# Selective scan on eight cores: a reordered opening, one tap for the B and C of two batches, and the copies of each first chunk moved from VectorE to ScalarE

## The chip, the cores and the metric

The kernel runs on all 8 NeuronCores of one Trainium2 chip. Each core runs the same program on the same inputs; only the batch that it finishes alone, late in the program, differs. The time of a run is the device time, in microseconds (us), of the slowest core. An execution under the profiler gives a trace of the slowest core (here core 2), from which every row below is taken, and the span and the granted TensorE clock of each core. In the rows PE is TensorE, PEld its weight loads, DVE VectorE, ACT ScalarE, POOL GpSimd and SP SyncE.

## The reference

The program is a stack of layers on an input of 8 batches of 512 tokens with 128 features. Only the second layer, a state-space scan, is changed. With u the normalised input it computes

```
z0, x0, z, xBC, dt = split(u @ W_in.T)        # 256, 256, 256, 288 and 8 columns; z is not used below
dt  = softplus(dt + dt_bias)                  # 8 heads
A   = -exp(A_log)
xBC = silu(causal_conv4(xBC) + conv_b)        # 4 taps along the tokens, each feature by itself
x, B, C = xBC[:256], xBC[256:272], xBC[272:288]
h_t = exp(dt_t * A) * h_(t-1) + dt_t * x_t * B_t      # state of 16 for each of 8 x 32 features
y_t = C_t . h_t + D_param * x_t
y   = layernorm(y); y = sigmoid(y @ W_gate.T + b_gate) * y
out = concat(silu(z0) * x0, y) @ W_out.T
```

All of it is in 32 bits, but for a decay table that the kernel holds as three bfloat16 parts.

## The kernel before, in words

All 8 batches go through the scan on every core. `mamba_scan` holds one program for each engine; semaphores alone order them, and within an engine the order is that of the code. A batch (`b`, 512 tokens) is cut into 4 chunks (`c`) of 128 tokens; `ci = 4b + c`. `u` and `v` are the two buffers that batches take in turn.

The opening (the pass `b = -1` of `batches`, lists `RATES`): the tokens are normalised (DVE and POOL), turned by PE (L1837), copied to `XT` by ACT (L1986), and the small product with `dtw` (L1827) gives the raw rates of all tokens in bank 0. Between them stand the projections (`project`, L1890) of batch 0. When all raw rates are there, DVE and ACT work out softplus (L2177 to L2190), PE sums along the tokens of a chunk with the matrices `tri` and `ones` (L1856, L1858), DVE splits the sums into three bfloat16 parts `cs` (L2201 to L2206), PE turns these in 32 steps (`turn_sums`, L1866), and ACT (first quarter, L2012) and DVE (three quarters, L2211) copy them to `cumT`.

`ITEMS` lists the seven projections of a batch: `bc` (16 rows of B, a gap, 16 rows of C: 48 rows), two halves of x, two of z0 and two of x0. For the first three ACT forms the tap of the current token (`first_tap`, L2026); the other three taps are added by DVE for `bc` and the first half of x (`other_tap`, L2224) and by POOL for the second half. While batch `b` is scanned, batch `b + 1` is projected and tapped: `PROJECTED` and `TAPPED` say after which chunk. A silu on ACT then gives `BT`, `CT` (`small_inputs`) and `xc`.

The scan of a chunk. PE: `chunk_front` of the next chunk (turn x and B, B times C), `chunk_differences` of the next chunk (L1918, L1921), `chunk_turn` of the previous one (L1949), then `chunk_back`: the carried state (L1934, not in a first chunk), the new state (L1935) and the product inside the chunk (L1942); then projections of the next batch. ACT: a copy of the turned x (L2061) and the exponential of the differences (L2068). POOL: two weightings of x (L2111, L2112) and the fading of the state (L2118). DVE: `finish` of the previous chunk (L2282, or in a first chunk the plain copy L2284), `advance` (L2260 and L2262, or in a first chunk the plain copy L2264), `skip` (L2272), `mix` of the next chunk (L2236, L2246), then taps. L1942 waits for `finish` of the chunk before it, `finish` for L1949, and L2260 for L1935.

Of the kernel before, what the change touches and what calls it, by code (L numbers as in the profile page):

```python
# [13 lines left out]
P = 128  # L14
# [5 lines left out]
N = SEQ  # L20
# [1701 lines left out]
def mamba_scan(env):  # L1722
# [4 lines left out]
    with ExitStack() as ctx:  # L1727
# [3 lines left out]
        bct = sb("bct", [P, 2, P])  # L1731
        yT = sb("yT", [P, DI])
# [5 lines left out]
        sel32 = spare[:, 2 * MH * P:3 * MH * P]  # L1738
# [24 lines left out]
        triangled = sem("triangled")  # L1763
# [26 lines left out]
        ITEMS = [("bc", 0, 48), ("xs", 0, P), ("xs", 1, P), ("z0", 0, P), ("z0", 1, P), ("x0", 0, P), ("x0", 1, P)]  # L1790
# [8 lines left out]
        EARLY_ROWS = {3: 2, 4: 3, 6: 4}  # L1799

# [13 lines left out]
        @block.sync  # L1814
        def _(sp):

            sp.wait_ge(x_turned, 6)
            sp.dma_start(sel32[:, :], env["s_in"]).then_inc(slanded, 16)

        @block.tensor  # L1820
        def _(pe):
            def turned_rows():
# [6 lines left out]

                for g in range(G):  # L1830
# [8 lines left out]
                    if g == FIRST_ROWS - 1:  # L1839
                        pe.wait_ge(x_copied, 1)  # L1840
# [12 lines left out]
            def cumulative_sums():  # L1853

                pe.wait_ge(steps, 8)
# [4 lines left out]
            def turn_sums():  # L1860

                pe.wait_ge(steps, 14)
                pe.wait_ge(cs_cleared, 1)
                for q in range(4):
                    for c in range(8):
                        mm = pe.transpose(banks[2 + q].bitcast(BF16)[0:96, c * P:(c + 1) * P], cs[:, q * 8 + c, :], idb[:, :])  # L1866
                    mm.then_inc(cum_turned, 1)

            def sums_copied():
                pe.wait_ge(prep, 2)  # L1870
                pe.wait_ge(cum_copied, 1)
                pe.wait_ge(cum_cleared, 1)

            RATES = [turned_rows, cumulative_sums, turn_sums, sums_copied]

            def project(b, v, k):
# [3 lines left out]
                if b == 0:  # L1880
                    if k in (4, 5):
                        pe.wait_ge(p1_dve, k - 3)
                    elif k == 6:
                        pe.wait_ge(p1_act, 5)
                elif k < 4:
                    pe.wait_ge(p1_dve, b * 4 - 1 + k)
                else:
                    pe.wait_ge(p1_act, b * 5 + k - 1)
                a = WL[name][0] + m * P
                pe.matmul(bank_of(b, k)[0:rows, :], env["W"][:, a:a + rows], XT[:, bass.ds(b * N, N)],  # L1890
                          start=True, stop=True).then_inc(p1_full, 1)

            def chunk_front(b, u, c):
# [7 lines left out]
                if ci == 0:  # L1901
# [50 lines left out]
            def one(b, u, scan, proj):  # L1952
# [15 lines left out]
                if proj:  # L1968
                    chunk_front(b + 1, v, 0)
# [8 lines left out]
        def _(act):  # L1978
            act.sem_inc(decay, 1)

            def rates():
# [14 lines left out]
                wide_input(0, 1)  # L1996
                act.wait_ge(steps, 3)
                act.activation(ry, rt, ACT.Exp).then_inc(act_done, 1)
                act.wait_ge(steps, 4)
                act.activation(rln, ru, ACT.Ln).then_inc(act_done, 1)  # L2000

            def decays():
                act.wait_ge(cum_sums, 2)
                act.activation(flat(ecum[:, :, :]), banks[1][:, 0:NT * MH], ACT.Exp).then_inc(act_done, 1)
                act.activation(flat(etot[:, :, :]), banks[4][:, 0:NT * MH], ACT.Exp).then_inc(act_done, 1)
# [571 lines left out]
```

## Time and profile before

| | |
|---|---|
| median of three timed runs | 808.56 us (808.52 to 897.15) |
| the profiled execution | 809.34 us, of which the span of the slowest core 807.6 us |
| spans of the 8 cores | 801.3 to 807.6 us |
| busy in the span | PE 630.4 us (78%), DVE 536.7 (66%), ACT 355.0 (44%), POOL 222.3 (28%) |
| the scan on core 2 | opening from 96.0 us, first chunk's product 136.5, eight batches to 313.5 |

The highest of the three runs was disturbed and is left out. A row of the timeline gives the start in us from the span's start, the length in us, the engine, the line, the operation, what it writes and reads, how many instructions in a row it stands for, and in brackets how long the engine had been idle and what ended that.
### The profile page before, as it was taken

The page shows a single profiled execution, that of the slowest core. Times are in us where ns is not written, and L with a number is a line of the kernel's source. Part 1 is how long each engine was busy: PE and PEld are TensorE (multiplying, and loading weights), DVE is VectorE, ACT ScalarE, POOL GpSimd, SP SyncE. Part 2 cuts the span into 40 slices and gives each one's busy share as a digit, 9 for nine tenths or more (in the row PEclk, how much of TensorE's full clock was granted, in tenths as well). Part 3 has the DMA queues.
Part 4 walks back from the last instruction along what each step waited for, and adds up shares of the span by engine and source line. Part 5 has one row for each costly group of instructions (what it writes and reads, how often), then busy time and mean ns, then how long its engine had stood idle before and what let it go on. Part 6 is the DMA issues. An engine that isn't in the chain of part 4 may idle for free. (4 is left out here: it accounts for less than half of the span.)

```text
span 807.6 us, 10749 instructions; the slowest of 8 cores (801.3 to 807.6 us)
## 1 busy us (share of the span) xinstructions
PE 630.4 (78%) x3551; PEld 376.2 (47%) x3585; DVE 536.7 (66%) x1478; ACT 355.0 (44%) x590; POOL 222.3 (28%) x289
## 2 busy tenths in 40 slices
PE   0899696999999996999797877998495525578975
PEld 0786364444444443777686453222253302343433
DVE  4566857788887887452686668881676767557623
ACT  1354473667666663433354332366222243132451
POOL 0300152554544562534752151000011303200000
PEclk9999887999999996999899796699697656577998
DMA  9200000000000000000300001100000000002000
GB/s 254 75 1 1 0 27 1 2 1 1 1 2 1 1 1 2 1 1 1 104 1 0 2 1 38 32 1 1 1 0 1 0 0 0 0 9 62 2 1 14
DMA packets 5727, 13.06 MB, mean 16 GB/s; under 512 B 1352, under 2 KB 4264, under 8 KB 5288
## 3 DMA queue, kind: packets, MB, share of 16 engines
q1 hardware_dynamic: 5240, 9.38, 3.8%
q10 hardware_dynamic: 432, 2.99, 1.4%
q8 instruction: 29, 0.48, 0.2%
q14 instruction: 26, 0.21, 0.1%
HBM read 9.25 MB, written 0.26 MB: 12 GB/s over the span
## 5 line engine op out<-in xcount | busy, mean ns | idle before, releaser
L1623 DVE TENSOR_REDUCE a_mx<-PS 128x1 f32<-128x512 f32 (+3 forms) x128 | 67.8, 583 | 21.0 <-PE PS L1453 12.7
L1563 ACT ACTIVATE a_Pb<-PS 128x1024 f32<-128x1024 f32 (+3 forms) x64 | 52.8, 866 | 58.7 <-PE PS L1488 29.9
L1890 PE MATMUL PS<-XT,W 128*128 128x512 f32 (+1 forms) x112 | 63.8, 682 | 0.0
L458 ACT ACTIVATE r_gates<-PS,W 128x256 f32<-128x256 f32 x96 | 40.9, 473 | 47.1 <-PE PS L415 45.0
L409 PE MATMUL PS<-XT,W 128*128 128x256 f32 x192 | 49.6, 397 | 1.7 <-DMA own_slot<-own 1.7
L415 PE MATMUL PS<-r_c,W 128*128 128x256 f32 x192 | 48.0, 387 | 0.0
L1451 PE MATMUL PS<-Ks,Qs 128*128 128x512 bf16 (+3 forms) x120 | 42.8, 401 | 6.2 <-DVE a_mx L1623 3.7
L2246 DVE SCALAR_TENSOR_TENSOR XN<-XN,ms_bct 128x1024 f32<-128x1024 f32 x32 | 41.2, 1289 | 3.6
L409 PEld LDWEIGHTS PS<-XT,W 128*128 128x128 f32 x192 | 37.9, 199 | 7.7 <-DMA own_slot<-own 2.1
L2068 ACT ACTIVATE XN<-PS 128x1024 f32<-128x1024 f32 x32 | 32.9, 1029 | 17.8 <-PE PS L1921 17.7
L415 PEld LDWEIGHTS PS<-r_c,W 128*128 128x128 f32 x192 | 36.8, 197 | 4.9
L319 DVE SCALAR_TENSOR_TENSOR X<-PS,X 128x512 f32<-128x512 f32 x16 | 11.0, 689 | 41.9 <-PE PS L304 38.4
L2111 POOL TENSOR_TENSOR ms_xw<-ms_xt,mb_ws 128x256 f32<-128x256 f32 x32 | 21.3, 665 | 62.7 <-ACT ms_xt L2061 62.7
L1486 PE MATMUL PS<-Qs,Ks 128*128 128x512 bf16 (+3 forms) x123 | 34.0, 352 | 5.4 <-DMA Qs<-a_mT 3.5
L526 DVE TENSOR_TENSOR r_tmp<-r_gates,r_c 128x256 f32<-128x256 f32 x32 | 17.6, 551 | 29.3 <-ACT r_gates L458 28.8
L2224 DVE SCALAR_TENSOR_TENSOR ms_acc<-PS,W,ms_acc 48x511 f32<-48x511 f32 (+5 forms) x48 | 35.6, 741 | 1.4 <-ACT ms_acc L2026 0.4
L289 PE MATMUL PS<-W,own_XN 128*128 128x128 f32 x28 | 9.4, 467 | 32.0 <-DVE own_XN L261 27.3
L396 PE MATMUL PS<-W,XN 128*128 128x128 f32 x64 | 11.1, 311 | 26.7 <-DVE XN L367 26.7
L1451 PEld LDWEIGHTS PS<-Ks,Qs 128*128 128x128 bf16 x128 | 12.5, 103 | 41.4 <-DVE a_mx L1623 31.6
L2426 POOL TENSOR_TENSOR mo_gy<-mo_gt,mo_nT 128x512 f32<-128x512 f32 x16 | 20.3, 1270 | 38.8 <-ACT mo_gt L2408 38.8
L2461 PE MATMUL PS<-mo_nT,W 128*128 128x512 f32 x64 | 30.7, 626 | 0.1
L1502 PE MATMUL PS<-a_Pb,Va 128*32 128x512 f32 (+3 forms) x256 | 29.0, 525 | 0.4 <-ACT a_Pb L1563 0.4
(405 smaller groups left out, 1552.6 us busy)
## 6 DMA issues: line engine op xcount, KB each, us to landing
W<-w ACTq DMA_DIRECT2D x1, 1900.0 KB, 17.7
W<-w SPq DMA_DIRECT2D x1, 1900.0 KB, 21.5
WE<-e SPq DMA_DIRECT2D x1, 1536.0 KB, 9.5
X<-x SPq DMA_DIRECT2D x2, 512.0 KB, 8.7
X<-x ACTq DMA_DIRECT2D x2, 512.0 KB, 9.0
Qs<-a_qparts SPq DMA_DIRECT2D x12, 80.0 KB
Ks<-a_kparts SPq DMA_DIRECT2D x12, 80.0 KB
r_w_raw<-q SPq DMA_DIRECT2D x1, 560.0 KB, 7.8
```

What stands on the lines that cost most here:

```text
L409: pe.matmul(banks[3 * h_ + k][:, 0:HALF], w(wx), rows, start=True, stop=False)
L415: pe.matmul(banks[3 * h_ + k][:, 0:HALF], w(u), c[:, h_, :], start=False, stop=True).then_inc(sums_ready, 1)
L458: act.activation(gates[:, h_, k, :], banks[3 * h_ + k][:, 0:HALF], fn, bias=w(b)).then_inc(gate_ready, 1)
L1451: mm = pe.matmul(bank[:, 0:cols], Qs[:, h, qt * P:(qt + 1) * P], Ks[:, h, 0:cols], start=True, stop=not causal)
L1486: mm = pe.matmul(bank[:, q0:N], Ks[:, h, kt * P:(kt + 1) * P], Qs[:, h, q0:N], start=True, stop=not causal)
L1563: act.activation(Pb[:, kt % 2, 2 * pair:2 * pair + 2, q0:N], PS[:, 2 * pair:2 * pair + 2, q0:N], ACT.Exp).then_inc(exped, 1)
L1623: take(kind, n, lambda bank: dve.tensor_reduce(mx[:, g % 2, qt * JH + j:qt * JH + j + 1], bank[:, 0:cols], AX_X, ALU.max))
L1890: pe.matmul(bank_of(b, k)[0:rows, :], env["W"][:, a:a + rows], XT[:, bass.ds(b * N, N)], start=True, stop=True).then_inc(p1_full, 1)
L2068: act.activation(Eb[:, ci % 2, :, :].rearrange("p (q h) t -> p q (h t)", q=2), PS[:, 0:2, :], ACT.Exp).then_inc(decay, 1)
L2224: dve.scalar_tensor_tensor(acc[0:rows, i, j:N], bank[0:rows, 0:N - j], w("convw", rows)[:, i * DCONV + 3 - j:i * DCONV + 4 - j], acc[0:row ...
L2246: dve.scalar_tensor_tensor(Eb[:, p, :, :], Eb[:, p, :, :], 1.0, bct[:, p, :].unsqueeze(1).to_broadcast([P, MH, P]), ALU.min, ALU.mult).the ...
L2461: mm = pe.matmul(banks[2 + m], env["W"][:, a:a + P], nT[:, u, k, :], start=(k == 0), stop=(k == 1))
```

## The change

Three parts, all inside `mamba_scan`.

The opening. Twelve products of the unit matrix with itself stand first on PE (`AWAITING_NORM`), ahead of the wait for normalised tokens. The first projections wait for two `XT` copies instead of one. The selection matrix is fetched after four turns of tokens instead of six, to another place, and its two casts stand on DVE ahead of the softplus steps. Softplus has one step less before the exponential and one less at its end. DVE takes the sums for the split straight after the first of the two sum products instead of after both exponentials; the step that used the second sum comes after the split. PE turns only two of the four quarters, then waits for the first quarter's copy, does `chunk_differences` of chunk 0, and turns the other two quarters (`turn_rest`) ahead of `chunk_front` of chunk 0. `chunk_front` waits for the last quarters in chunk 1 instead of chunk 0.

B and C of two batches. For an even batch two projections are made, its own into rows 0 to 63 of the bank and the next batch's into rows 64 to 127, each with 64 weight columns; one `first_tap` and three `other_tap` steps on 128 rows then serve both. For an odd batch `bc` has no projection and no tap; PE, ACT and DVE only count their semaphores on. The tap weights for the 128 rows, `cwbc`, come from four small POOL copies at the start of the opening.

The first chunk's copies. The plain copies of the state and of the output in the first chunk of a batch are made by ACT (`first_state`, `first_y`) instead of DVE.

```diff
+        AWAITING_NORM = 12
...
+                for _ in range(AWAITING_NORM):
+                    pe.matmul(banks[5][:, 0:P], w("ident"), w("ident"), start=True, stop=True)
...
                     if g == FIRST_ROWS - 1:
-                        pe.wait_ge(x_copied, 1)
+                        pe.wait_ge(x_copied, 2)
...
             def turn_sums():
-                pe.wait_ge(steps, 14)
+                pe.wait_ge(steps, 12)
                 pe.wait_ge(cs_cleared, 1)
-                for q in range(4):
-                    for c in range(8):
-                        mm = pe.transpose(banks[2 + q].bitcast(BF16)[0:96, c * P:(c + 1) * P], cs[:, q * 8 + c, :], idb[:, :])
-                    mm.then_inc(cum_turned, 1)
+                turn_part(0)
+                turn_part(1)
...
             def sums_copied():
                 pe.wait_ge(prep, 2)
                 pe.wait_ge(cum_copied, 1)
                 pe.wait_ge(cum_cleared, 1)
+                pe.wait_ge(act_done, 5)
+
+            def turn_rest():
+                pe.wait_ge(steps, 13)
+                turn_part(2)
+                turn_part(3)
...
+                if k == 0 and b % 2:
+                    pe.sem_inc(p1_full, 1)
+                    return
                 a = WL[name][0] + m * P
+                if k == 0:
+                    pe.matmul(bank_of(b, k)[64:64 + rows, :], env["W"][:, a:a + rows], XT[:, bass.ds((b + 1) * N, N)],
+                              start=True, stop=True)
                 pe.matmul(bank_of(b, k)[0:rows, :], env["W"][:, a:a + rows], XT[:, bass.ds(b * N, N)],
                           start=True, stop=True).then_inc(p1_full, 1)
...
-                if ci == 0:
+                if ci == 1:
                     pe.wait_ge(rest_copied, 3)
...
                 if proj:
+                    if not scan:
+                        turn_rest()
                     chunk_front(b + 1, v, 0)
...
+            def first_state(b):
+                act.wait_ge(s_sums, b * 4 + 1)
+                act.activation(H[:, :], banks[5][0:16, 0:DI], ACT.Copy).then_inc(state, 1)
+
+            def first_y(b):
+                act.wait_ge(y_sums, b * 4 + 1)
+                act.activation(Y[:, b * 4, :], banks[4][:, DI:2 * DI], ACT.Copy).then_inc(y_used, 1)
...
                     if scan and c < TPG - 1:
                         chunk_inputs(ci)
+                    if scan and c == 1:
+                        first_y(b)
                     if scan and c < TPG - 1 or proj and c == TPG - 1:
                         chunk_decay(ci)
+                    if scan and c == 0:
+                        first_state(b)
...
-                step(dve.tensor_scalar(ra, rx, -1.0, None, ALU.mult))
-                step(dve.tensor_tensor(rt, rx, ra, ALU.min))
+                step(dve.scalar_tensor_tensor(rt, rx, -1.0, rx, ALU.mult, ALU.min))
                 dve.wait_ge(act_done, 2)
                 step(dve.tensor_scalar(ru, ry, 1.0, None, ALU.add))
-                step(dve.tensor_scalar(ra, ru, -1.0, None, ALU.add))
-                step(dve.tensor_tensor(ra, ry, ra, ALU.subtract))
+                step(dve.scalar_tensor_tensor(ra, ru, 1.0, ry, ALU.subtract, ALU.subtract))
+                step(dve.scalar_tensor_tensor(ra, rx, 0.0, ra, ALU.max, ALU.subtract))
                 dve.wait_ge(act_done, 3)
-                dve.tensor_tensor(ra, ra, rln, ALU.add).then_inc(logged, 1)
-                dve.wait_ge(logged, 1)
-                step(dve.scalar_tensor_tensor(dt[:, :, :], rx, 0.0, ra, ALU.max, ALU.add))
+                step(dve.tensor_tensor(dt[:, :, :], ra, rln, ALU.add))
...
             def sums():
-                select_rows()
-                dve.wait_ge(act_done, 5)
+                dve.wait_ge(cum_sums, 1)
                 step(dve.tensor_copy(flat(rcum), banks[1][:, 0:NT * MH]))
...
+                if k == 0 and b % 2:
+                    dve.sem_inc(taps, 1)
+                    if j == DCONV - 1:
+                        dve.sem_inc(p1_dve, 1)
+                    return
...
                 if c:
+                    dve.wait_ge(s_sums, ci + 1)
...
-                else:
-                    dve.tensor_copy(H[:, :], banks[5][0:16, 0:DI]).then_inc(state, 1)
...
-                else:
-                    dve.tensor_copy(row(Y, ci), own).then_inc(y_used, 1)
```

Three places show where instructions moved. The first is PE at the start of the opening; L1837 (L1841 in the change) turns tokens, L1890 (L1911, and L1909 for the second batch's rows) projects. Before:

```order
L1837 MATMUL PS<-W,XN 128x128 x8
L1890 MATMUL PS<-XT,W 48x512
L1890 MATMUL PS<-XT,W 128x512
L1837 MATMUL PS<-W,XN 128x128 x4
L1827 MATMUL PS<-W,XT 128x8 x4
```

In the change:

```order
L1833 MATMUL PS<-W 128x128 x12
L1841 MATMUL PS<-W,XN 128x128 x8
L1909 MATMUL PS<-XT,W 64x512
L1911 MATMUL PS<-XT,W 64x512
L1911 MATMUL PS<-XT,W 128x512
L1841 MATMUL PS<-W,XN 128x128 x4
L1829 MATMUL PS<-W,XT 128x8 x4
```

Twelve products now stand ahead of the first turn, and one more projection ahead of the third. The second place is PE at the end of the opening, from the turned sums to the first chunk. Before:

```order
L1866 MATMUL PS<-mb_idb,mb_Y 96x128 x32
L1918 MATMUL PS<-ms_nsel,mb_cumT 128x512
L1921 MATMUL PS<-mb_cumT,ms_sel 128x128 x4
L1918 MATMUL PS<-ms_nsel,mb_cumT 128x512
L1921 MATMUL PS<-mb_cumT,ms_sel 128x128 x4
L1908 MATMUL PS<-W,ms_xc 128x128 x2
```

In the change:

```order
L1873 MATMUL PS<-mb_idb,mb_Y 96x128 x16
L1939 MATMUL PS<-ms_nsel,mb_cumT 128x512
L1942 MATMUL PS<-mb_cumT,ms_sel 128x128 x4
L1939 MATMUL PS<-ms_nsel,mb_cumT 128x512
L1942 MATMUL PS<-mb_cumT,ms_sel 128x128 x4
L1873 MATMUL PS<-mb_idb,mb_Y 96x128 x16
L1929 MATMUL PS<-W,ms_xc 128x128 x2
```

Half of the turns moved behind the differences of chunk 0, and still stand ahead of its `chunk_front`. The third place is DVE in the first chunk of a batch whose next batch is odd, from `mix` of chunk 1 to `mix` of chunk 2. Before:

```order
L2246 SCALAR_TENSOR_TENSOR XN<-XN,ms_bct 128x1024
L2224 SCALAR_TENSOR_TENSOR ms_acc<-PS,W,ms_acc 48x511
L2224 SCALAR_TENSOR_TENSOR ms_acc<-PS,W,ms_acc 48x510
L2224 SCALAR_TENSOR_TENSOR ms_acc<-PS,W,ms_acc 48x509
L2284 COPY mb_Y<-PS 128x256
L2260 TENSOR_TENSOR ms_t<-PS,mb_ecum 128x256
L2262 TENSOR_TENSOR ms_H<-ms_Hd,PS 16x256
L2272 SCALAR_TENSOR_TENSOR ms_yT<-ms_xc,W,PS 128x128 x2
L2236 TENSOR_TENSOR ms_bct<-PS,W 128x128
L2246 SCALAR_TENSOR_TENSOR XN<-XN,ms_bct 128x1024
```

In the change:

```order
L2299 SCALAR_TENSOR_TENSOR XN<-XN,ms_bct 128x1024
L2313 TENSOR_TENSOR ms_t<-PS,mb_ecum 128x256
L2315 TENSOR_TENSOR ms_H<-ms_Hd,PS 16x256
L2323 SCALAR_TENSOR_TENSOR ms_yT<-ms_xc,W,PS 128x128 x2
L2289 TENSOR_TENSOR ms_bct<-PS,W 128x128
L2299 SCALAR_TENSOR_TENSOR XN<-XN,ms_bct 128x1024
```

Three taps and a copy left DVE between the two `mix` steps; where the next batch is even the three taps stay, on 128 rows.

## Rows read from the trace of the kernel before

**Rows 1.** Busy time by stretch: stretch, its length, PE, PEld, DVE, ACT, POOL, PEclk.

```profile
98.60:104.60 6.00, 5.97 (x14) 2.77 (x15) 5.78 (x22) 1.19 (x2) 5.94 (x8) 0.50 0.01 3
118.50:131.90 13.40, 7.17 (x38) 4.77 (x38) 7.97 (x19) 6.06 (x9) 0.00 (x0) 0.50 0.00 1
```

**Rows 2.** The same view of two halves of one batch of the scan.

```profile
189.43:198.43 9.00, 7.62 (x70) 3.99 (x69) 8.41 (x17) 6.14 (x9) 5.39 (x6) 1.00 0.00 0
198.43:211.93 13.50, 13.23 (x92) 6.65 (x97) 11.24 (x27) 9.24 (x14) 6.46 (x9) 1.00 0.01 1
```

**Rows 3.** Timeline of DVE, first chunk of the fourth batch.

```profile
208.92 2.29 DVE L2224 SCALAR_TENSOR_TENSOR ms_acc<-PS,W,ms_acc 48x511 f32<-48x511 f32 x3
211.35 0.42 DVE L2284 COPY mb_Y<-PS 128x256 f32<-128x256 f32 x1
211.93 0.42 DVE L2260 TENSOR_TENSOR ms_t<-PS,mb_ecum 128x256 f32<-128x256 f32 x1 [0.16 <-PE PS L1935]
...
213.50 1.23 DVE L2246 SCALAR_TENSOR_TENSOR XN<-XN,ms_bct 128x1024 f32<-128x1024 f32 x1
```

**Rows 4.** Timeline of PE from the third batch's last chunk into the fourth's first.

```profile
198.49 0.65 PE L1942 MATMUL PS<-XN,ms_xdt 128*32 128x128 f32 x16 [1.15 <-DVE mb_Y L2282]
...
206.14 0.65 PE L1942 MATMUL PS<-XN,ms_xdt 128*32 128x128 f32 x16
206.72 2.12 PE L1890 MATMUL PS<-XT,W 128*48 128x512 f32 x4
208.67 0.38 PE L1908 MATMUL PS<-W,ms_xc 128*128 128x128 f32 x2
```

**Rows 5.** Timeline of PE, first chunk of the last batch, which has no projections.

```profile
298.26 0.64 PE L1942 MATMUL PS<-XN,ms_xdt 128*32 128x128 f32 x16
```

**Rows 6.** Timeline of DVE in the same chunk.

```profile
302.39 0.42 DVE L2260 TENSOR_TENSOR ms_t<-PS,mb_ecum 128x256 f32<-128x256 f32 x1 [0.73 <-PE PS L1935]
```

**Rows 7.** Timeline of PE behind the scan: full-width records at half and at full clock.

```profile
317.28 1.97 PE L2441 MATMUL PS<-W,mo_yn 128*128 128x128 f32 x8 [5.76 <-DVE mo_yn L2375]
...
325.61 1.95 PE L304 MATMUL PS<-W,mo_ml 128*128 128x128 f32 x16
```

**Rows 8.** Timeline of PE at the start of the opening.

```profile
98.63 1.96 PE L1837 MATMUL PS<-W,XN 128*128 128x128 f32 x8 [6.17 <-DVE XN L1807]
100.52 3.95 PE L1890 MATMUL PS<-XT,W 128*48 128x512 f32 x4
```

**Rows 9.** Timeline of ACT in the second half of the opening.

```profile
117.78 1.28 ACT L1998 ACT_TABLE_LOAD   x1
119.08 0.42 ACT L1998 ACTIVATE mb_Y<-mb_Y 128x256 f32<-128x256 f32 x1
...
129.16 1.02 ACT L2012 ACTIVATE mb_cumT<-PS 96x1024 bf16<-96x1024 bf16 x1 [2.30 <-PE PS L1866]
```

**Rows 10.** Timeline of DVE in the opening.

```profile
96.01 0.18 DVE L232 TENSOR_SCALAR ms_ve<-MV 128x32 f32<-128x32 f32 x1 [0.60 <-PEq L341]
...
125.53 0.42 DVE L2201 COPY mb_Y<-PS 128x256 f32<-128x256 f32 x1 [1.53 <-ACT mb_etot L2005]
...
127.56 0.43 DVE L2206 TENSOR_TENSOR mb_Y<-mb_Y 128x256 bf16<-128x256 f32 x1
...
131.72 0.69 DVE L2211 COPY mb_cumT<-PS 96x1024 bf16<-96x1024 bf16 x1 [0.17 <-PE PS L1866]
...
134.62 1.34 DVE L2246 SCALAR_TENSOR_TENSOR XN<-XN,ms_bct 128x1024 f32<-128x1024 f32 x1
```

**Rows 11.** Timeline of PE at the end of the opening.

```profile
122.73 1.22 PE L1856 MATMUL PS<-mb_Y,W 128*128 128x256 f32 x2 [2.78 <-DVE mb_Y L2190]
...
128.04 3.65 PE L1866 MATMUL PS<-mb_idb,mb_Y 128*96 128x128 bf16 x32 [3.24 <-DVE mb_Y L2206]
...
136.49 0.39 PE L1935 MATMUL PS<-ms_xw,ms_xt 128*16 128x256 f32 x1 [1.18 <-POOL ms_xdt L2112]
```

**Rows 12.** Busy time of one stretch in the scan at half clock; columns as in Rows 1.

```profile
152.40:156.00 3.60, 3.60 (x9) 1.43 (x6) 1.99 (x9) 2.21 (x4) 0.76 (x1) 0.53 0.00 0
```

## The prediction on record

> **What bounds the kernel now.** I read the scan first, since it lasts 177 of 807.6 us and two of the three parts act on it. The busy time by stretch cuts one batch (22.5 us) in two halves with opposite limits [rows 2]. In the 9.00 us from 189.43 DVE is busy 8.41 (93%) and PE 7.62: there DVE sets the pace, and PE waits 1.15 for `finish` at L1942 [rows 4]. In the 13.50 us from 198.43 to the next `advance`, PE is busy 13.23 (98%) and DVE 11.24 (83%): there PE sets the pace. The timelines confirm it at the seam: t1 (L2260) of chunk 1 starts 0.16 after DVE has gone idle, released by PE's L1935 [rows 3]. So the reader should ask of each edit in which half it lies. Everything that the change takes from DVE, the three taps (2.29) and the plain copies (0.42 for the output's, and I take the same for the state's) [rows 3], lies in the second half, where DVE waits for PE at the end already. Nothing of it lies in the DVE half.
>
> **B and C, and the copies: DVE's share.** On DVE four batches lose three taps, 4 x 2.29 = 9.2 us, and eight lose two copies, 8 x 0.84 = 6.7: 15.9 us in all. The even batches' taps on 128 rows instead of 48 I cost at nothing: a tap of 511 columns takes 2.29 / 3 = 0.76 and a copy of 256 columns 0.42, so time goes with columns, and the full-width copy is no slower for its rows. By the argument above the 15.9 us become wait at L2260: worth nothing.
>
> The last batch is the test. It has no projections and no taps at all, DVE has little to do there, and t1 still waits 0.73 for PE [rows 6]. Its t1 starts 302.39 - 298.26 = 4.13 us behind L1942 of the first chunk [rows 5, 6], against 211.93 - 206.14 = 5.79 with the two projections [rows 3, 4]. The difference, 1.66, is most of the two projections' 208.67 - 206.72 = 1.95 us: in this half a projection of PE is worth nearly its own time.
>
> **B and C: PE's share.** One projection costs 1.95 / 2 = 0.97 [rows 4]. The odd batches, projected while batches 0, 2, 4 and 6 are scanned, lose theirs: 4 x 0.97 = 3.9 us. The batches 2, 4 and 6 get a second product instead, of 64 weight columns into the other half of the bank's rows. If the two run one behind the other, 3 x 0.97 = 2.9 us come back; if side by side, nearly nothing. The trace has no 64-column pair, but it has the nearest thing: L1942, 16 records of 128 columns, each into a quarter of the rows, takes 0.65 [rows 4], while 16 full-width records of 128 columns take 1.95 [rows 7]. Quarters written to different rows run about three at a time, so I take two halves side by side at +0.1 each, 0.3 in all. Loop: -3.9 + 0.3 = **-3.6**, with ends -3.9 and -1.0.
>
> **Copies on ACT: the waits they add.** `first_y` waits for the first chunk's turn, and behind it on ACT stands the exponential for chunk 2, which `mix` (L2246) of chunk 2 wants at 213.50 [rows 3]. The turn was there by 211.35. A copy on ACT at the cost of its 128x256 step is 0.42, an exponential of 1024 columns I take at the 1.02 of the copy of that size [rows 9]: 211.35 + 0.42 + 1.02 = 212.8, so 0.7 to spare, and ACT has 9.24 busy of 13.50 [rows 2]. Cost nothing; were the cover gone, at most 8 x 0.42 = 3.4. `first_state` waits for L1935, and behind it stand only first taps, which have the whole of the PE half. POOL's fade and PE's L1934 want the state only in chunk 1.
>
> **The opening, its start.** Before, PE idles 6.17 us and starts the first turns at 98.63 [rows 8]; DVE enters at 96.01 [rows 10], which I take as the moment from which PE could work. The first 6.00 us from there are granted 0.50, that is 1.2 GHz, with PE busy 5.97 [rows 1]. The twelve products are 24 records of 128 columns, at half clock 0.21 to 0.25 each (1.97 / 8 in [rows 7]): 5.0 to 5.9 us, so they end at 101.0 to 101.9, past 98.63. Taken at 101.3 the first turns start 2.7 later. What is given back depends on the clock. If the full clock comes as long after PE resumes as before (104.6 - 98.6 = 6.0 us), it is there at 102.0, the turns take about 1.5 instead of 1.96, and the projections, four records of 512 columns, 1.95 instead of 3.95 [rows 7, 8], with about 0.6 for the second `XT` copy ahead of them. The third group of turns then starts at 101.3 + 1.5 + 0.6 + 2.0 = 105.4 against 104.3: +1.1. If the clock rises at once, the sum is about -0.1; if the projections stay at half clock, +3.2.
>
> **The opening, its end.** The step saved ahead of the exponential gains nothing, since the exponential waits for a table load of 1.28 that ends with its start [rows 9]; the step saved at the end gains one 0.42. The first sum product so starts at 122.73 + 1.1 - 0.4 = 123.4 [rows 11]. Its result is there 1.22 later, and five steps instead of six, 5 x 0.41 = 2.05 of the 127.99 - 125.53 = 2.46 [rows 10], lead to the turns at 126.7, against 128.04 [rows 11]: 1.35 earlier. But only 16 turns (1.8 us) go first. Then PE waits some 0.4 for ACT's copy of 1.02 [rows 9], does the differences of chunk 0, whose 2 x (512 + 4 x 128) columns are those of 16 turns, 1.8 at the half clock that this stretch was granted [rows 1] and 0.9 at full, and turns the rest (1.8): the last turn ends at 126.7 + 1.8 + 0.4 + 1.8 + 1.8 = 132.5, where before it was 128.04 + 3.65 = 131.7. Behind it I keep the 4.24 from the last copy's start to the end of `mix` (131.72 to 134.62 + 1.34 [rows 10]): 136.75. Before, the first chunk's products started at 136.49, held by POOL's L2112 for 1.18 [rows 11]. Opening: **+0.3**, with ends -0.9 (early clock) and +2.4 (late clock), as 0.8 of the start's loss is won back.
>
> **The sum** is -3.6 + 0.3 = -3.3 on the profiled execution's 809.34: 806.0. That execution is 0.78 above the median, so the forecast is **805.3 us**. Its own range is 808.56 - 4.8 = 803.8 to 808.56 + 1.4 = 810.0.
>
> **The rivals.**
>
> *DVE is the bound throughout.* It is the engine with the least slack after PE, and PE's busy time may flatter it. All 15.9 us would count: 808.56 - 15.9 = 792.7. Against it stands the wait of t1 for PE in both kinds of batch [rows 3, 6]. Chance 0.1. The Trainium skill, page "Perfetto Trace Analysis", section "Identifying the Most-Contended Engine", takes the engine with the highest occupancy as the one to improve and warns that PE's matmul busy share is no good measure, its weight loads being a better one; by that DVE (83%) stands over PEld (6.65 of 13.50, 49%) and this rival's 792.7 would be the time. The trace does not agree at the seam, where PE ended DVE's wait.
>
> *The change does not do what it says.* The two 64-column products run one behind the other: loop -1.0, the projections of the opening 0.97 longer. 808.56 - 1.0 + 0.3 + 0.97 = 808.8: no change. For it: two full-width projections in a row showed no overlap [rows 4]. Chance 0.2.
>
> *Slower: the opening is held.* The twelve products keep PE past the first ready tokens, and the clock stays at 0.50 through the projections; the loss is +2.4, and with the pair serial at half clock (another 1.95) +4.35; with a loop of -1.0: 808.56 + 3.35 = 811.9. It decides once the third group of turns starts later than about 108, since the opening then loses more than the loop can give. For it: the clock stood at 0.50 with PE busy 5.97 of 6.00 [rows 1]. Chance 0.12.
>
> *A clock dip more or less on the slowest core.* In the scan the clock falls for a stretch of 3.60 us to 0.53 though PE is busy throughout [rows 12]: 3.60 x (1 - 0.53) = 1.7 us of work lost. One or two fewer, or one more: about 802 or 807. Chance 0.08.
>
> **How the numbers follow.** Forecast 0.5, the rivals 0.1, 0.2, 0.12 and 0.08. The predicted time is the forecast's, 805.3. The range goes from two dips below the forecast's good end, rounded to 800.5, to 810.5, past its bad end; left out are the rival at 792.7 and most of that at 811.9. Two per cent are 16.2 us, which is about what a measurement of this kernel can tell from no change; only the first rival comes near it. Faster by more than that 0.04, within 0.94, slower 0.02.
>
> **What the changed trace would show.** First turns at about 101.3, and the granted clock from 101 to 105 near full; a batch period that alternates, about 0.97 shorter where the next batch is odd, hardly shorter where it is even; t1's wait for PE grown by the taps and copies; L1942's 1.15 wait for `finish` unchanged; the pair of 64-column products in little more than one; `mix` of chunk 2 not held by ACT. The prediction is wrong if the DVE half has become shorter, if t1 no longer waits for PE, if the pair takes 1.95, or if the opening differs by more than 2.5.

## The result, and the profile after

The change is slightly faster: 805.5 us (median of 7 runs) against 808.99 (7 runs), ratio 0.9949 with a 95% interval of 0.9934 to 0.9964, which is 4.1 us less (2.9 to 5.3). The forecast was 3.3 less and 805.3. One of the seven runs of the changed kernel and two of the kernel before were disturbed, that is, some cores showed a lower granted clock than the others, and the ratio leaves them out; on the chips of the experiments nearly every run was, so that no time of theirs decides.

| | before | after |
|---|---|---|
| profiled execution, span of the slowest core | 809.34, 807.6 | 806.31, 804.5 |
| median span of a die's four cores | 805.6 and 804.4 | 800.1 and 800.1 |
| busy DVE | 536.7 | 520.8 |
| busy PE, ACT, POOL | 630.4, 355.0, 222.3 | 638.2, 356.5, 227.5 |

DVE lost the 15.9 us that were worked out, and the time fell by a quarter of that. The trace is of core 7 now, where the one before was of core 2; lines have moved: L1890 is L1911 (L1909 for the second batch), L1935 is L1956, L1942 is L1963, L1949 L1970, L2246 L2299, L2260 L2313, L2282 L2333.

**The scan.** PE, first products of batches 2, 3 and 4, to be held against [rows 4, 5]:

```profile
182.64 0.65 PE L1963 MATMUL PS<-XN,ms_xdt 128*32 128x128 f32 x16
...
204.04 0.64 PE L1963 MATMUL PS<-XN,ms_xdt 128*32 128x128 f32 x16
204.61 0.64 PE L1909 MATMUL PS<-XT,W 128*64 128x512 f32 x1
...
226.80 0.65 PE L1963 MATMUL PS<-XN,ms_xdt 128*32 128x128 f32 x16 [0.40 <-DVE mb_Y L2333]
```

Batch 2, whose next batch is odd, takes 204.04 - 182.64 = 21.40, batch 3 takes 22.76. Such distances I call periods. DVE in the same two batches, to be held against [rows 3, 6]:

```profile
187.44 0.42 DVE L2313 TENSOR_TENSOR ms_t<-PS,mb_ecum 128x256 f32<-128x256 f32 x1 [1.95 <-PE PS L1956]
...
209.85 0.42 DVE L2313 TENSOR_TENSOR ms_t<-PS,mb_ecum 128x256 f32<-128x256 f32 x1 [0.72 <-PE PS L1956]
```

t1 waits 1.95 and 0.72 for PE, where it waited 0.16: most of DVE's relief became waiting. The two halves that [rows 2] show, cut at the same instructions (t1 of batch 2, its last chunk's products, t1 of batch 3; same columns), keep their limits' order: DVE is busy 8.30 of 8.88, then PE 13.42 of 13.53. PE's wait for `finish` is still 1.15, but the DVE half is 0.12 shorter than its 9.00:

```profile
187.44:196.32 8.88, 7.68 (x65) 3.87 (x57) 8.30 (x17) 6.29 (x10) 5.39 (x6) 1.00 0.00 0
196.32:209.85 13.53, 13.42 (x105) 6.95 (x106) 10.43 (x26) 9.54 (x16) 7.26 (x9) 1.00 0.00 1
```
```profile
196.38 0.65 PE L1963 MATMUL PS<-XN,ms_xdt 128*32 128x128 f32 x16 [1.15 <-DVE mb_Y L2333]
```

**The opening.** PE (L1833 are the twelve products of the unit matrix, called dummies from here on), to be held against [rows 8, 11]; the block's first step on DVE is now at 96.33, 0.32 later than in [rows 10]:

```profile
96.05 5.46 PE L1833 MATMUL PS<-W 128*128 128x128 f32 x24 [3.26 <-PEq L341]
101.31 1.50 PE L1841 MATMUL PS<-W,XN 128*128 128x128 f32 x8
103.54 0.64 PE L1909 MATMUL PS<-XT,W 128*64 128x512 f32 x1 [0.74 <-ACT XT L2009]
103.55 0.64 PE L1911 MATMUL PS<-XT,W 128*64 128x512 f32 x1
...
105.52 0.60 PE L1841 MATMUL PS<-W,XN 128*128 128x128 f32 x4
...
123.34 1.22 PE L1860 MATMUL PS<-mb_Y,W 128*128 128x256 f32 x2 [2.24 <-DVE mb_Y L2241]
...
126.72 1.94 PE L1873 MATMUL PS<-mb_idb,mb_Y 128*96 128x128 bf16 x16 [1.31 <-DVE mb_Y L2250]
...
130.62 1.91 PE L1873 MATMUL PS<-mb_idb,mb_Y 128*96 128x128 bf16 x16
...
137.02 0.64 PE L1963 MATMUL PS<-XN,ms_xdt 128*32 128x128 f32 x16 [1.14 <-DVE XN L2299]
```

The two 64-column products start within 0.01 us of each other. The granted clock by stretch, columns as in [rows 1]:

```profile
96.05:101.25 5.20, 5.20 (x24) 5.20 (x25) 4.48 (x18) 1.73 (x3) 3.96 (x8) 0.50 0.01 3
101.25:102.20 0.95, 0.95 (x7) 0.95 (x6) 0.95 (x5) 0.00 (x0) 0.95 (x2) 0.50 0.00 0
102.20:105.55 3.35, 2.61 (x12) 1.03 (x11) 3.08 (x11) 1.09 (x2) 3.29 (x5) 1.00 0.00 0
123.30:132.50 9.20, 7.55 (x47) 5.91 (x48) 4.09 (x9) 3.42 (x6) 0.00 (x0) 0.50 0.01 3
```

Half clock under the dummies and the first turns, full from 102.2 and so under the projections, half again at the sums. On the eight cores the full clock came 4.9 to 5.9 behind the block's first step on DVE.

### The profile page after: what moved, and what is told of

It reads as the page before. It is cut to its first block and busy times, and to the rows that moved or that the text cites. A ratio compares the mean times of both kernels' runs of the same rounds, so it can differ in the third digit from the quotient of the medians.

```text
span 804.5 us, 10846 instructions; the slowest of 8 cores (798.8 to 804.5 us)
## 1 busy us (share of the span) xinstructions
PE 638.2 (79%) x3609; PEld 383.0 (48%) x3609; DVE 520.8 (65%) x1448; ACT 356.5 (44%) x602; POOL 227.5 (28%) x293
## 5 line engine op out<-in xcount | busy, mean ns | idle before, releaser
L1911 PE MATMUL PS<-XT,W 128*128 128x512 f32 (+1 forms) x104 | 56.5, 653 | 0.0
L1451 PE MATMUL PS<-Ks,Qs 128*128 128x512 bf16 (+3 forms) x128 | 47.6, 422 | 5.2 <-DVE a_mx L1623 3.1
L2299 DVE SCALAR_TENSOR_TENSOR XN<-XN,ms_bct 128x1024 f32<-128x1024 f32 x32 | 41.4, 1294 | 3.6
L1486 PE MATMUL PS<-Qs,Ks 128*128 128x512 bf16 (+3 forms) x128 | 36.2, 361 | 5.7 <-DMA Qs<-a_mT 4.9
L1963 PE MATMUL PS<-XN,ms_xdt 128*32 128x128 f32 x512 | 24.0, 281 | 11.2 <-DVE mb_Y L2333 9.1
L2165 POOL TENSOR_TENSOR ms_Hd<-ms_H,mb_etot 16x256 f32<-16x256 f32 x24 | 25.4, 1059 | 25.1 <-ACT ms_H L2070 14.1
L396 PE MATMUL PS<-W,XN 128*128 128x128 f32 x64 | 11.2, 311 | 26.2 <-DVE XN L367 26.2
```

Of the source, the lines that this page charges most:

```text
L1451: mm = pe.matmul(bank[:, 0:cols], Qs[:, h, qt * P:(qt + 1) * P], Ks[:, h, 0:cols], start=True, stop=not causal)
L1486: mm = pe.matmul(bank[:, q0:N], Ks[:, h, kt * P:(kt + 1) * P], Qs[:, h, q0:N], start=True, stop=not causal)
L2165: pool.tensor_tensor(heads(Hd[:, :]), heads(H[:, :]), per(etot, ci, 16), ALU.mult).then_inc(faded, 1)
L2299: dve.scalar_tensor_tensor(Eb[:, p, :, :], Eb[:, p, :, :], 1.0, bct[:, p, :].unsqueeze(1).to_broadcast([P, MH, P]), ALU.min, ALU.mult).the ...
```

## The experiments

Each experiment is judged by distances inside its trace, on all eight cores. Two tables carry them. First the periods in the scan, over the eight cores, without those that a half-clock stretch lengthened, in us:

| kernel | batches 2, 4, 6 (next is odd) | batch 1 (next is even) |
|---|---|---|
| before | 22.5 | 22.52 |
| changed | 21.4 | 22.40 |
| e2, pair alone | 21.4 | 22.55 |
| e3, copies alone | 22.4 | 22.39 |
| e8, changed, projection back | 22.4 | 22.40 |
| e10, changed, two taps back | 21.4 | 22.40 |
| e7, changed, three taps back | 24.6 to 25.1 | 22.41 |

(For e7 no core shows a shorter one.) Batch 3 takes 22.87 before, 22.76 in the changed kernel, 22.55 in e2 and 22.39 in e3. Second the opening, in us behind the block's first step on DVE:

| kernel | third group of turns | first sum product | first products |
|---|---|---|---|
| before | 8.1 to 8.3, one core 7.0 | 26.4 to 26.8, 25.3 | 39.8 to 40.7 |
| changed | 8.7 to 9.2 | 26.5 to 27.0 | 39.7 to 40.7 |
| e2, no dummies, five cores | 8.8 to 9.2 | 27.1 to 27.6 | 40.2 to 41.5 |
| e2, the other three | 9.2 | 32.6 | 46.7 to 46.8 |
| e1, five cores | 8.1 to 8.4 | 25.9 to 26.2 | 39.6 to 40.0 |
| e1, three cores | 7.1 to 7.4 | 24.9 to 25.2 | 37.7 to 38.1 |
| e5, no dummies, four cores | 8.9 to 9.2 | 26.7 to 27.2 | 39.8 to 40.9 |
| e5, the other four | 9.2 | 32.1 | 44.5 to 44.6 |
| e6, six dummies, five cores | 8.9 to 9.2 | 26.8 to 27.0 | 40.3 to 40.7 |
| e6, three cores | 6.9 to 7.4 | 24.7 to 25.2 | 37.6 to 37.7 |
| e11 | 6.9 to 9.2 | 24.7 to 27.0 | 34.9 to 36.7 |
| e12, seven cores | 6.9 to 7.4 | 24.7 to 25.2 | 34.4 to 35.4 |
| e12, the eighth | 8.6 | 26.4 | 36.1 |

**e1: the opening alone.** The changed kernel with `project`, the taps, the copies and the wait for one `XT` copy as before.

> The kernel before with the opening's edits alone (B and C one batch at a time, the copies on VectorE). Theory: the opening is worth about nothing, because what the dummy products buy in clock they take in waiting, and what the sums give the split of the turns takes back; the first chunk's products stand 40.2 us (39.7 to 40.7) behind the block's first step on VectorE (the kernel before: 39.8 to 40.7 over the cores), the batch periods are those of before (22.52), and the time is within 1 us of before. Rival: the shorter opening is where the changed kernel won its 3 to 4 us: first products at 37 us or less, ratio about 0.995.

Periods as before (22.51), but that batch 0, 22.83 before, takes 22.51 too: 0.3 that the opening's edits win inside the scan. Five cores stand where the theory put them; there the full clock came 4.8 to 5.4 behind the block's first step. On the other three it came at 2.5 to 4.5, and they are 2 us earlier: the opening's edits alone change little, the clock's moment changes more than they do.

**e2: B and C of two batches, alone.** The kernel before with the changed `project`, `first_tap`, `other_tap`, `small_inputs` and `cwbc`, and its wait for the second `XT` copy.

> The kernel before with B and C of two batches tapped together, alone. Theory (TensorE sets the pace where the taps stand): a period falls by one projection, 0.99 us, to 21.5 where the next batch is odd and stays at 22.5 (22.4 to 22.6) where it is even; in all -3.9 us, ratio 0.995. Rival (VectorE is the bound): the periods fall with the taps, by 2.3 us, to 20.2 where the next batch is odd; -9 us, ratio 0.989. Rival (the two 64-column products run one behind the other): 23.5 where the next is even, -1 us in all.

21.4 and 22.55: -1.1 where the next batch is odd, +0.03 where it is even. The pair runs side by side, and both rivals are out. Its opening, without dummies, is the worst of all on three cores: there the granted clock stayed at half until 22 us behind the block's first step.

**e3: the copies alone.**

> The kernel before with the first chunk's two copies on ScalarE, alone. Theory: VectorE's relief of 0.84 us a batch is worth nothing, but the output's copy no longer stands behind the taps, so that the products of chunk 1 overlap the state's products ahead of them: each of seven periods falls by 0.11 to 22.41; -0.8 us, ratio 0.999. Rival (nothing at all, and the 0.11 comes of the pair): periods of 22.52, ratio 1.000. Rival (VectorE is the bound): 21.7, -6.7 us, ratio 0.992.

-0.13 in every period, and batch 3 loses its longer time as well. Where it begins, shows PE in chunk 1, first before, then in e3 (core 2 of each):

```profile
211.29 0.60 PE L1935 MATMUL PS<-ms_xw,ms_xt 128*16 128x256 f32 x2
211.83 0.64 PE L1942 MATMUL PS<-XN,ms_xdt 128*32 128x128 f32 x16
```
```profile
164.04 0.39 PE L1935 MATMUL PS<-ms_xw,ms_xt 128*16 128x256 f32 x1
164.06 0.42 PE L1942 MATMUL PS<-XN,ms_xdt 128*32 128x128 f32 x6
164.27 0.38 PE L1935 MATMUL PS<-ms_xw,ms_xt 128*16 128x256 f32 x1
164.49 0.60 PE L1942 MATMUL PS<-XN,ms_xdt 128*32 128x128 f32 x10
```

From the first of these to the end of L1942 it is 1.18 before and 1.05 in e3. The output's copy no longer stands behind the taps, so L1942 does not wait for it and runs side by side with the 16-row products of L1935. But this is not yet what shortens the period: t1 of that chunk stands 5.79 behind the batch's first products in both kernels. The 0.13 is won behind it, in the DVE half. With the projections behind L1942 ACT's taps and POOL's first addition come 0.13 earlier, 9.88 instead of 10.01 behind the first products, and `mix` of chunk 3 (L2246, in e3 L2258), which starts at 12.06 and 12.05 and has POOL's work beside it, is shorter by 0.12 (batch 2, first products at 183.63 before and 181.27 in e3):

```profile
193.64 1.27 POOL L2124 TENSOR_TENSOR ms_acc<-ms_acc,XN 128x511 f32<-128x511 f32 x1 [2.79 <-ACT ms_shifted L2031]
195.69 1.45 DVE L2246 SCALAR_TENSOR_TENSOR XN<-XN,ms_bct 128x1024 f32<-128x1024 f32 x1
```
```profile
191.15 1.28 POOL L2136 TENSOR_TENSOR ms_acc<-ms_acc,XN 128x511 f32<-128x511 f32 x1 [2.66 <-ACT ms_shifted L2031]
193.32 1.33 DVE L2258 SCALAR_TENSOR_TENSOR XN<-XN,ms_bct 128x1024 f32<-128x1024 f32 x1
```

That POOL is why `mix` is shorter is read from rows that stand beside each other, and was not tried apart.

**e8: the projection back on PE, the taps still gone.**

```diff
                 if k == 0 and b % 2:
-                    pe.sem_inc(p1_full, 1)
+                    pe.matmul(bank_of(b, k)[0:rows, :], env["W"][:, a:a + rows], XT[:, bass.ds(b * N, N)],
+                              start=True, stop=True).then_inc(p1_full, 1)
                     return
```

> The changed kernel with one product of 64 weight columns put back on TensorE for odd batches, into the bank that the taps no longer read (added work, the output unchanged). Theory: TensorE sets the pace there, the periods rise by a projection from 21.4 to 22.4 where the next batch is odd, the ratio to before goes to 0.999 to 1.000. Rival: the gain came with VectorE's taps, and the periods stay at 21.4 to 21.6.

22.4: of the 1.1 that the odd batches gained only the 0.1 is left that e3 shows for the copies alone. Taking the taps from DVE is worth nothing while the projection stays.

**e7: the taps back on DVE, the projection still gone.**

```diff
                 if k == 0 and b % 2:
-                    dve.sem_inc(taps, 1)
+                    dve.scalar_tensor_tensor(spin[:, j:N], bank[0:P, 0:N - j], cwbc[:, 3 - j:4 - j],
+                                             acc[:, 2, j:N], ALU.mult, ALU.add).then_inc(taps, 1)
```

> The changed kernel with three tap steps of 128 rows put back on VectorE for odd batches, into a tile that nobody reads (added work, the output unchanged). Theory: VectorE's relief beside the projections is worth nothing, the periods stay at 21.4 where the next batch is odd (to 21.6) and the ratio at 0.995. Rival: VectorE is the bound, the periods rise by up to 2.3 us to 23.7, and the ratio to before is 1.005.

The theory fell, and the periods rose by more than the taps take. One batch, DVE, PE and POOL, of the changed kernel (core 0) and of e7 (core 4):

```profile
179.44 0.65 PE L1963 MATMUL PS<-XN,ms_xdt 128*32 128x128 f32 x16
184.25 0.42 DVE L2313 TENSOR_TENSOR ms_t<-PS,mb_ecum 128x256 f32<-128x256 f32 x1 [1.95 <-PE PS L1956]
190.50 1.33 DVE L2299 SCALAR_TENSOR_TENSOR XN<-XN,ms_bct 128x1024 f32<-128x1024 f32 x1
193.18 0.64 PE L1963 MATMUL PS<-XN,ms_xdt 128*32 128x128 f32 x16 [1.15 <-DVE mb_Y L2333]
193.49 1.08 POOL L2171 TENSOR_TENSOR ms_acc<-ms_acc,ms_shifted 128x509 f32<-128x509 f32 x1
200.84 0.64 PE L1963 MATMUL PS<-XN,ms_xdt 128*32 128x128 f32 x16
```
```profile
180.96 0.64 PE L1964 MATMUL PS<-XN,ms_xdt 128*32 128x128 f32 x16
186.25 0.42 DVE L2316 TENSOR_TENSOR ms_t<-PS,mb_ecum 128x256 f32<-128x256 f32 x1 [0.21 <-DVE ms_spin L2272]
192.51 2.52 DVE L2302 SCALAR_TENSOR_TENSOR XN<-XN,ms_bct 128x1024 f32<-128x1024 f32 x1
192.87 1.08 POOL L2172 TENSOR_TENSOR ms_acc<-ms_acc,XN 128x510 f32<-128x510 f32 x1
194.09 1.89 POOL L2172 TENSOR_TENSOR ms_acc<-ms_acc,ms_shifted 128x509 f32<-128x509 f32 x1
196.38 0.64 PE L1964 MATMUL PS<-XN,ms_xdt 128*32 128x128 f32 x16 [2.49 <-DVE mb_Y L2336]
205.65 0.64 PE L1964 MATMUL PS<-XN,ms_xdt 128*32 128x128 f32 x16
```

t1 stands 5.29 behind the first products instead of 4.81: 0.48 late, released by the taps. Then `mix` of chunk 3 meets POOL's last two tap additions, at another place than in the changed kernel, and takes 2.52 instead of 1.33, which makes the last chunk's products 1.68 late. PE so waits 2.49, and behind that wait its clock falls:

```profile
196.40:202.40 6.00, 6.00 (x28) 2.92 (x29) 3.47 (x14) 2.59 (x5) 0.64 (x2) 0.72 0.01 3
```

From there to the next batch it is 9.27 instead of 7.66. 0.48, 1.2 and 1.61 make the 3.29. The first is shown by its row; that POOL and the wait are the causes of the other two is read from what lies beside them, and was not tried apart.

**e10: two of the three taps back.** As e7, but the first of the three only counts.

> The changed kernel with two of three tap steps put back on VectorE for odd batches, into a tile that nobody reads (added work, the output unchanged). Theory: with the projection gone t1 of chunk 1 waits 1.95 us for TensorE, so two taps of 0.76 (1.53) fit, while three (2.29 and 0.21 of their own wait) don't, and what they are late is made worse behind it by mix meeting GpSimd and by TensorE's clock; the periods stay at 21.4 (to 21.6) where the next batch is odd. Rival (each tap on VectorE costs its time there): about 23 or more.

21.4, and t1 (core 0) still waits for PE, by what is left of 1.95 - 1.53:

```profile
183.06 0.42 DVE L2319 TENSOR_TENSOR ms_t<-PS,mb_ecum 128x256 f32<-128x256 f32 x1 [0.51 <-PE PS L1957]
```

**e4: all sums turned in a row,** then the differences; `turn_rest` goes, and `turn_sums` waits for the step that reads the fifth bank ahead of the third quarter.

> The changed kernel, but all four quarters of the sums turned in a row, ahead of the differences of chunk 0. Theory: in the changed kernel the opening's end hangs on VectorE (last copy of sums, two gated products, mix), and the differences put ahead of the second half of the turns hold that copy back by some 2 us; without the split the last copy starts 2 us earlier and the first products stand 1.3 us (0.9 to 1.7) earlier than in the changed kernel, at 38.9 us instead of 40.2; ratio to before about 0.9935. Rival: the early differences are what lets ScalarE's exponential and mix start early, and without them the first products stand 0.5 to 1 us later: ratio about 0.996.

On the three cores with the changed kernel's clock the first products stand at 39.4 to 39.5, against 40.14 to 40.57 there on cores with the same sum product: 0.8 to 1.0 earlier, at the low end. On the other five (37.1 to 38.3) the clock was full for part of the stretch. Batch 0 then takes 0.3 of it back: 21.80 instead of 21.51, on cores 2 and 6 among others.

**e6 and e5: six dummies, and none.**

> The changed kernel with six dummy products instead of twelve. Theory: twelve end 2.4 us later than the first tokens are ready and hold the turns back, while the clock rises 4.6 to 5 us after TensorE has begun, whether the products or the turns keep it busy; six end when the tokens are ready, so that the first turns start 2.6 to 2.8 us behind the block's first step instead of 5.0, the third group of turns at 7.3 instead of 8.7 to 9.2, and the first products 1.0 to 1.6 earlier than the changed kernel's 39.7 to 40.7. Ratio to before about 0.9935. Rival: the twelve are what brings the full clock to the projections; with six they run at 1.2 GHz, the third group starts at 9 or later and nothing is won.

> The changed kernel without dummy products. Theory: with six of them the full clock came late on five of eight cores (8.5 us behind the block's first step), as in the kernel before, and early with twelve on all (4.4 to 5.0); with none it comes late on most cores, the projections run at 1.2 GHz, the third group of turns starts 9.0 to 9.4 behind the block's first step and the first products stand at 40.4 to 41: what the twelve cost in waiting they just give back, 0.3 us more or less. Rival: the twelve only hold the turns back; without them the third group starts at 8.2, as before, and the first products at 39.5.

e6 went both ways: the turns start 2.8 behind the block's first step on all cores, but on five the third group is no earlier than with twelve. There the clock stayed at half through turns and projections (core 0), and the copy of tokens left PE idle 0.69 between them:

```profile
98.10:103.90 5.80, 5.11 (x14) 2.43 (x15) 5.54 (x22) 1.20 (x2) 5.74 (x8) 0.50 0.01 3
```

In e5 the theory came near on four cores only, where the full clock came at 8.5 to 9.5. On the others PE had half clock far longer (core 1, two stretches):

```profile
97.20:104.00 6.80, 6.08 (x16) 2.83 (x17) 6.54 (x22) 1.19 (x2) 6.74 (x8) 0.50 0.01 2
104.00:114.40 10.40, 10.40 (x40) 8.34 (x39) 6.12 (x9) 5.48 (x9) 2.44 (x1) 0.50 0.16 50
```

and the first products came 4 us later: the full clock came at 21.7 to 22.0. With twelve it came at 4.9 to 5.9 on the eight cores of the changed kernel, not at the 4.4 to 5.0 that were expected here. In the six kernels with twelve (changed, e4, e7, e8, e10, e11) the first sum product stands at 27.0 or earlier on all 48 cores; in e5 and e2, which have none and wait for the second `XT` copy, it stands at 32 or later on 7 of 16. So against none the twelve cost 2.4 us of waiting and buy the clock; that they only hold the turns back is refuted. The kernel before and e3, without dummies but also without the pair and its wait for a second copy, show no core later than 26.8: the twelve make good what the pair's own opening loses. Six do so as well: in e6 the first sum product stands at 27.0 or earlier on all cores, and 2 us earlier on three.

**e9: six dummies, whole turns, the front of chunk 0 ahead of its differences.**

> The changed kernel with six dummy products, all sums turned in a row, and the front of chunk 0 with its copy on ScalarE ahead of the differences and the exponential. Theory: the waits so removed add up, 1.5 us at the projections, 0.9 at the turns (as measured without the split), 0.6 at the copy and the weighting behind it; the first products stand 37 us (36.3 to 37.8) behind the block's first step instead of 40.2, ratio to before about 0.991. Rival: what is won at the start is waited for again, at the tables of ScalarE and at the softplus chain, and the first products stay at 39 or later; ratio 0.994.

36.7 to 40.0, three cores at 39.9 or more: the theory fell. The clock stood at half until 43 us behind the block's first step on those, and four cores took 24.7 to 24.8 for batch 0 instead of 21.5. So less waiting in one place seems to have been paid in clock in another.

**e11: the gaps at the sums partly filled.** e4 with dummies in PE's two waits, four ahead of the first sum product and two ahead of the turns.

```diff
+                for _ in range(4):
+                    pe.matmul(banks[3][:, 0:P], w("ident"), w("ident"), start=True, stop=True)
                 pe.wait_ge(steps, 7)
```

> The changed kernel with all sums turned in a row, and four dummy products ahead of the first sum product and two ahead of the turns, where TensorE waits for softplus and for the split. Theory: TensorE's waits there are why the granted clock stands at 0.50 through the turns and the differences; with the gaps filled the clock is full by then, 32 turns take 1.9 to 2.6 us instead of 3.65, and the first products stand at 37.4 (36.8 to 38) behind the block's first step, as on the cores where the clock happened to be full, instead of 39.4; ratio to before about 0.991. Rival: the clock falls while TensorE still does products of eight columns, and some dummies behind that don't bring it back; first products at 39.3 to 40, ratio 0.994.

36.3 to 36.7 on six cores, 34.9 and 35.4 on the two whose clock came early: better than expected. The 32 turns (core 6) take 1.99, against 3.65 in [rows 11]:

```profile
124.28 1.99 PE L1880 MATMUL PS<-mb_idb,mb_Y 128*96 128x128 bf16 x32 [1.28 <-DVE mb_Y L2250]
```

**e12: the start's gap filled too.** e11 with six dummies at the start and two behind the second group of turns, where e6 had its wait.

> The kernel with all sums turned in a row and the gaps ahead of the sums filled, with six dummy products at the start instead of twelve, and two more behind the second group of turns, where TensorE waits 0.7 us for the copy of tokens. Theory: that wait is why the full clock came late with six (8.5 us behind the block's first step); without it the clock is full at about 5, as with twelve, but the turns start at 2.8 instead of 5.0; the third group of turns at 7.3 to 7.9 instead of 8.7 to 9.2, the first products at 35 (34.6 to 35.7) instead of 36.3 to 36.6, ratio to before about 0.988. Rival: the wait has nothing to do with it, the clock comes late on most cores, the third group starts at 9 or later and the first products stay at 36.3 to 37.

Seven cores as the theory has it or a little better, one at 36.1. The median core's first products stand at 35.1, against 40.25 in the changed kernel and 40.3 before. This is the version to take further; what of these 5 us is left in the time of the whole kernel remains to be measured.

## Why the prediction was right, and where it was not

**The sum.** The time was forecast within 0.2 us, by terms that were off by more. Adding the shortest period of each of the seven batches gives 158.25 before and 153.57 after: -4.7, of which 0.3, in batch 0, are the opening's (e1). So the loop is worth -4.4, where -3.6 was forecast and -3.9 was the end of its range; the opening, whose first products stand at 40.30 and 40.25 on the median core, is worth -0.3, where +0.3 was forecast. -4.7 lies inside the measured interval (-5.3 to -2.9), but that does not prove the sum, since the two traces differ in more. On core 7 the last product is at 303.33 instead of 309.22 on core 2, 5.9 earlier, in which one half-clock stretch fewer has its part (below). The span is only 3.1 shorter; the rest went behind the scan, where the change edits nothing, and why is open. So that 805.3 and 805.5 lie so close is luck; what the runs bear out is the direction and some 4 us.

**A clock dip more or less,** the fourth rival, came beside the forecast. In the scan before, core 2 had two half-clock stretches (batches 0 and 4: 24.52 and 24.21, where cores without one take 22.83 and 22.51), core 7 of the changed kernel has one (batch 1: 24.11 for 22.40): 1.7 us each. Over eight cores the seven periods show 13 such stretches before and 7 after, in one execution each; whether the change or chance took them away is open.

**"Worth nothing" is the step that failed.** The prediction wrote off DVE's 15.9 us, since t1 waited for PE already. It waited 0.16. A projection less on PE asks DVE to be 0.97 earlier at that place, and it had 0.16 to give. With the copy gone too, three taps are still 0.48 late (e7) and two just fit (e10). e8 and e7 are the two halves of this: without the taps the projection's 0.99 is not won by itself, without the projection the taps cannot stay. The prediction's number came out because the change removes both, but its reason would have forecast e7 at 21.4. That most of the relief became waiting was right: 1.95 and 0.72 at t1.

**Copies at nothing** was mis-sized, and one of the prediction's own signs of being wrong came: the DVE half has become shorter, by 0.13 (e3), the shorter `mix` of chunk 3. It is worth -0.13 a period where the next batch is even (e3, 22.52 to 22.39; 22.55 in e2 to 22.40 with both). Where it is odd the taps' going does the same by itself (e2, 21.4 with the copies on DVE), so that an odd batch is worth -1.12, the projection's 0.99 and this 0.13, and not -0.97. The waits added on ACT cost nothing, as forecast: `first_y` ends 186.67, the exponential behind it 187.58, and `mix` of chunk 2 starts at 189.01.

**The pair** was right: +0.03 by e2 for a forecast +0.1. The rival of products one behind the other would have shown 23.5.

**Two longer periods.** Batches 3 and 5 take 0.36 more than batch 1; before, only batch 3 did; in e1 it is batches 1 and 5, in e2 and e3 none. There DVE's second gated product is late, and PE waits for `finish` (0.40 in the row at 226.80). Why is open.

**The opening's steps** came within 0.2 us on this core, though its block began 0.32 later than core 2's: dummies of 5.46 for 5.0 to 5.9, first turns at 101.31 for 101.3, first sum product at 123.34 for 123.4, turns at 126.72 for 126.7, the last turn done at 132.5, `mix` done at 136.87 for 136.75. The full clock was forecast for 102.0, 6.0 us after PE resumes, and came at 102.2, 6.2 after (5.2 to 6.2 over the eight cores). But the reason was weaker than the number, an analogy with one trace: e2, e5 and e6 show that this moment varies with what PE does and from core to core, by 3 us of opening between the cores of e6, by 4.8 between those of e5 and by 6.6 between those of e2. The rival of a held opening has a true mechanism: half clock through the projections. Twelve dummies happen to keep it off; with six it came on five cores of eight.

**DVE as the bound throughout** is out: e8 has DVE without the taps and no gain. The Trainium skill, page "Perfetto Trace Analysis", section "Identifying the Most-Contended Engine", picks one engine by its occupancy, with the weight loads in place of the products for TensorE, which by the rows was DVE here (83% against 49% in the PE half). e8 and e7 differ from it: either engine alone holds the period.

## What to carry to other kernels

Where an engine waits 0.16 us for another, both are the bound: read from the wait how much a saving on either may win by itself, and take work from both at once. Before a filler product or a shorter chain is judged, look at the granted clock on all cores, since a short wait of TensorE can cost more behind it than it lasts (0.69 us in e6, against about 2 us that e12 won on most cores by filling it). Here it paid to fill the waits, not only the first of them: the median core's first products went from 40.25 to 35.1.

## What the runs showed of the hardware

- Dummy products in two waits of about 2 and 1 us brought the clock to full by the turns of the sums on seven of eight cores (on the eighth during them; in e4, without these products, on none); 32 bfloat16 turns took 1.99 instead of 3.65 us.
- A 1024-column step of VectorE took 2.52 instead of 1.33 us beside two GpSimd additions (128x510, then 128x509), and the second of these 1.89 instead of 1.08.
- TensorE was busy 10.40 of 10.40 us, with turns, projections and products of 8 columns, and the granted clock stayed at 0.50 (e5, core 1).
- Two products of 64 weight columns into the two halves of a bank's rows started 0.01 us apart; 16-row and 32-row products of different destinations ran side by side as well, once a wait between them had gone (1.05 instead of 1.18 us).
